# GpSimd makes the tile rows of one column in four in the first sort of a graph and expert layer

### Which function is being tuned?

```python
# x: 6250 x 256; src, dst: 100000 edges between the 6250 nodes
xn = layernorm(x)
def conv(x, W, b, src, dst):                       # mean over a node's edges
    msgs = (x @ W.T + b)[src]
    return segment_sum(msgs, dst) / max(segment_sum(1, dst), 1)
inputs = concat([conv(xn, W_in, b_in, src, dst), conv(xn, W_out, b_out, dst, src)])
x = x + gru_cell(inputs, xn) + linear_attention(xn)   # gates of 3 * 256; 8 heads
x = x + experts(layernorm(x))                         # 8 experts of 256-512-256, the best 2 of each node
```

### Which lines change?

GpSimd makes the tile row of slot 1 in the first sort with one comparison for each of the 100 columns concerned; VectorE skips that row too, and TensorE waits for GpSimd's semaphore before it uses the row. `gate_pool.wait` is a wait that is followed by an increment of a semaphore that nobody waits for. The later sorts are as before.

```diff
 ACT_SLOT = 3
+POOL_SLOT = 1
 R_RING = 4
...
         R = DenseSort(nc, ctx, s, "e", EP, CC, NBLK, ETILES, BINS_COUNTED * RING * COUNT_ROUNDS,
-                 BINS_MERGED * RING * MERGE_ROUNDS, 1, CC, R_RING, UNIT, (ACT_SLOT,))
+                 BINS_MERGED * RING * MERGE_ROUNDS, 1, CC, R_RING, UNIT, (ACT_SLOT, POOL_SLOT))
...
             nc.gpsimd.memset(acc[:, half:], 0.0).then_inc(cleared, 1)
+            pool.wait_ge(R.slots_ok, 1)
+            for i in range(CC // R_RING):
+                g = i * R_RING + POOL_SLOT
+                T.gate_pool.wait(pool, R.helpers[POOL_SLOT], i * R_RING + R_RING)
+                T.gate_pool.wait(pool, R.hot_used, g + 1)
+                nc.gpsimd.tensor_scalar(R.to_tile[0:EP, POOL_SLOT, 0, :], T.ramp16[0:EP, 0:ETILES], R.col[0:EP, g:g + 1],
+                                        None, ALU.is_equal).then_inc(R.helpers[POOL_SLOT], R_RING)
             for ch in range(NCH - 1):
                 G.gathers(nc, pool, A, ch)
```

### What does the profiler show before the change?

How to read it: one execution, slowest core, us unless ns; L and a number is a source line. 1 busy time by engine, 2 the same in 40 slices (tenths; PEclk the granted TensorE clock), 3 DMA queues, 4 the chain that set the end, 5 groups by cost and what they waited for, 6 DMA issues and landing times. The chain is left out here.

```text
span 3709.3 us, 81214 instructions
## 1 busy us (share of the span) xinstructions
PE 2808.6 (76%) x14287; PEld 1788.4 (48%) x14288; DVE 2518.1 (68%) x6554; ACT 1748.0 (47%) x4026; POOL 2052.8 (55%) x1999
## 2 busy tenths in 40 slices
PE   3558987777777777777777776777759999279984
PEld 3312114444434443434443435665547778179984
DVE  5379997888877888877888873333326774954442
ACT  1104554555553555554555555555553333146662
POOL 1020005677775677775677767666663330458884
PEclk9769998999998999998999998888959996579997
DMA  6100005677765677765677768888875553324445
GB/s 208 43 9 0 0 0 154 176 201 200 201 187 148 170 200 200 200 191 152 173 201 201 201 185 252 280 259 269 272 218 164 168 168 105 102 53 74 75 72 113
DMA packets 219149, 579.18 MB, mean 156 GB/s; under 512 B 36485, under 2 KB 80211, under 8 KB 218448
## 3 DMA queue, kind: packets, MB, share of 16 engines
q0 software_dynamic: 148192, 446.07, 45.4%
q1 hardware_dynamic: 56496, 90.64, 7.5%
q10 hardware_dynamic: 14400, 41.79, 3.0%
HBM read 512.21 MB, written 72.51 MB: 158 GB/s over the span
## 5 line engine op out<-in xcount | busy, mean ns | idle before, releaser
L950 POOL DMA_INDIRECT rows<-split_rows,other x1568 | 1549.5, 988 | 1013.4 <-issue 404.3
L958 ACT ACTIVATE apart<-ramp,minus 128x128 f32<-128x128 f32 x1952 | 677.1, 394 | 949.8 <-PE gps L988 928.5
L986 PE MATMUL gps<-rows,hot 128*128 x1952 | 653.9, 352 | 484.7 <-SPq L934 237.6
L712 PE MATMUL e_pp<-e_to_tile,e_to_slot 125*128 125x488 f16 x3200 | 841.3, 376 | 25.2 <-DVE e_to_tile L637 11.1
L986 PEld LDWEIGHTS gps<-rows,hot 128*128 128x128 f32 x1952 | 395.1, 202 | 855.0 <-issue 849.8
L973 DVE TENSOR_TENSOR acc<-acc,gps 128x258 f32 x976 | 413.0, 423 | 573.2 <-PE gps L988 543.2
L630 DVE SCALAR_TENSOR_TENSOR e_to_slot<-ramp,e_colsum,e_parts 125x256 f16<-125x256 f16 x1600 | 756.7, 479 | 2.4 <-DVE e_before L620 1.9
L988 PE MATMUL gps<-rows,hot 128*128 x1952 | 559.9, 302 | 0.0
L637 DVE TENSOR_SCALAR e_to_tile<-ramp,e_before 125x488 f16<-125x488 f16 x1500 | 541.9, 361 | 0.0
L962 ACT ACTIVATE hot<-apart,g_one 128x256 fp32r<-128x256 f32 x976 | 496.2, 508 | 31.6
L712 PEld LDWEIGHTS e_pp<-e_to_tile,e_to_slot 125*128 125x128 f16 x3200 | 213.6, 98 | 391.0 <-DVE e_to_tile L637 248.0
(11 more groups left out here) (347 smaller groups left out, 4575.9 us busy)
## 6 DMA issues: line engine op xcount, KB each, us to landing
rows<-split_rows,other POOLq DMA_INDIRECT x1568
pre_rows<-bpre ACTq DMA_DIRECT2D x49, 512.0 KB, 4.6
upre<-pre_rows SPq DMA_DIRECT2D x49, 512.0 KB, 3.7
split_rows<-both SPq DMA_DIRECT2D x49, 257.0 KB, 3.3
bparts<-split_rows ACTq DMA_DIRECT2D x49, 257.0 KB, 6.5
uparts<-split_rows SPq DMA_DIRECT2D x49, 257.0 KB, 3.7
raw<-in_w_dram SPq DMA_DIRECT2D x16, 512.0 KB, 4.7
x_rows<-acc SPq DMA_DIRECT2D x49, 128.0 KB, 1.7
```

What stands on the lines that cost most here:

```text
L712: last = self.nc.tensor.matmul(R.pp[q][:, 0:R.tiles], R.to_slot[0:m, k, j, q, :], R.to_tile[0:m, k, j, :], start=False, stop=False)
L950: nc.gpsimd.indirect_dma_start(out=self.rows[:, at:at + SPLIT].bitcast(F32), out_offset=None, in_=A.split_dram[:, :], in_offset=bass.Indir ...
L958: last = nc.scalar.activation(self.apart[:, q % 2, g, :], T.ramp32[:, :], ACT.Square, bias=self.minus[:, ch % 2, bass.ds(t, 1)])
L986: nc.tensor.matmul(self.ps[:, q % 2, 0:ACOLS], w, self.rows[:, bass.ds(at + g * SPLIT, ACOLS)], start=g == 0, stop=False)
```

### What were the times without the change?

| | before |
|---|---|
| median of 3 runs | 3712.26 us (3708.16 to 3717.02) |
| profiled execution, own time | 3711.03 us |
| its span | 3709.3 us |
| VectorE busy over the span | 2518.1 us (68%) |
| TensorE busy over the span | 2808.6 us (76%) |
| ScalarE busy over the span | 1748.0 us (47%) |
| GpSimd busy over the span | 2052.8 us (55%) |
| spread of the first sort | 309 to 545 us of the span |

### Faster or slower?

The edit cost 0.73% of the run time.

| | before | after |
|---|---|---|
| median | 3710.21 us (3706.81 to 3717.02, 4 runs) | 3742.53 us (3735.73 to 3745.28, 4 runs) |
| ratio to before | | 1.0073 (95% interval 1.0053 to 1.0093) |
| profiled execution, its span | 3709.3 us | 3734.0 us |
| first spread, from its first slot row to the first instruction behind it | 309.24 to 546.04, 236.8 us | 304.83 to 579.34, 274.5 us |

The kernel is slower by 20 to 35 us. The profiled spread is longer by 37.7 us, more than the kernel as a whole: in this one pair of profiles the spread began 4.4 us earlier and what lies behind it was 8.6 us shorter (3154.7 against 3163.3 us). Runs of one kernel differ by up to 18 us here. That part was not followed up.

A forecast was written before the change was run, and what follows sets the result against it. VectorE was taken to bound the first spread. In each four columns 0.26 us saved and 0.58 us lost turn 2.35 into 2.67 us; 100 times 0.32 us is 32 us slower: 3744 us, range 3712 to 3785 us.

The forecast's parts named there:

- VectorE bounds the spread, and a tile row less is worth 26 us: First spread: VectorE is busy for 235.41 of 236.00 us; 100 tile rows of 0.26 us fewer save 26 us.
- GpSimd's comparison takes 0.6 to 0.8 us, priced by its cast of 0.59 us: First spread: GpSimd's comparison with a scalar per partition takes 0.6 to 0.8 us, from a cast's 0.59 us for 488 elements.
- The wait for GpSimd's row is covered by three other columns and costs nothing more: First spread: three other columns cover the wait for GpSimd's row, so it adds nothing.
- VectorE stands still for nearly the whole GpSimd instruction: First spread: GpSimd holds up both kinds of VectorE instruction for its length less about 0.2 us, as in another stage.
- The predicted loss of 0.45 to 0.7 us: First spread: VectorE time lost beside GpSimd in each four columns, with a little added for changing over.
- the predicted 0.58 us: First spread: likeliest VectorE loss beside GpSimd in each four columns, where 0.26 us is saved.
- A lower TensorE clock could add 20 us: First spread: at the looser pace TensorE's clock could be lower and add some 20 us.
- The strongest way to the other side, VectorE keeping most of 26 us: First spread: GpSimd holds up only tile rows, or under 0.2 us; 3690 us; chance of faster by over 0.2%: 0.14.

### Why the prediction came out right in its time and wrong in its reason

The prediction said 3744 us and the time is 3742.5 us, but the sum arrived there by terms that did not hold; that the two times agree so closely is luck.

**The main cause of the slowdown is a circle between GpSimd and TensorE.** GpSimd has one buffer for its tile row, so it may begin a row only when TensorE has read the one before, and TensorE can't go on without the row. The comparison takes 1.88 us, and 0.85 us pass from its end, over TensorE's two matmuls, until the next begins: 2.73 us for four columns (once round the ring of four slots), where they had taken 2.35 at VectorE's pace. With a second buffer and the same instructions four columns took 2.43 us and the kernel was back at its time of before (ratio 1.0004, 0.9991 to 1.0017, against 1.0073 with the change). So 0.30 of the 2.73 us, 30 us over the hundred rounds, are the circle. The rest adds up to almost nothing: VectorE is spared 0.26 us in each round and, beside GpSimd, loses 0.34, so 2.35 - 0.26 + 0.34 + 0.30 = 2.73 us.

- *VectorE bounds the spread, and a tile row less is worth 26 us.* The first half held: before, it was busy for 235.41 of 236.00 us. The 26 us were not to be had in any of the kernels tried, since VectorE also pays for GpSimd's work.
- *GpSimd's comparison takes 0.6 to 0.8 us, priced by its cast of 0.59 us.* This term was mis-sized: alone, with VectorE idle, it took 1.50 us, 2.5 ns for each of 488 elements against the cast's 0.83 ns, and in the spread, beside VectorE, 1.88 us. A like shape on the same engine isn't the same price when the operation is another one.
- *The wait for GpSimd's row is covered by three other columns and costs nothing more.* This is the step that failed. By estimate it would have been right for a comparison of 0.7 us: 0.7 and the measured 0.85 us are less than the 2.09 us that VectorE was to take. With 1.88 us it is the path: TensorE's matmuls waited for GpSimd in 99 of the hundred rounds, 89 us in total.
- *VectorE stands still for nearly the whole GpSimd instruction.* The direction was right, the share wrong. With GpSimd's rows made but not read by anybody (3755.86 us, ratio 1.0120), VectorE lost 0.51 us for a comparison of 1.88 us; with the second buffer 0.34 us for one of 2.13 us. The predicted loss of 0.45 to 0.7 us was near this only because a length less than half as long was taken with a share three to five times too large; and the predicted 0.58 us happens to be near the 0.34 us of this loss and the 0.30 us of the circle together. The Trainium skill (page "SBUF — State Buffer", section "SBUF: two separate sides") says that the port pair which the two engines share is an exclusive lock: GpSimd's instruction, or a VectorE instruction that is in a two-port mode or has two inputs in SBUF (against a GpSimd instruction that reads SBUF), holds it for its whole length, whichever starts first, and the other blocks fully. The subtractions in the token sort of this kernel agree (a VectorE instruction on 98 elements took 2.27 us beside one of 2.34 us). The comparisons do not: 0.34 to 0.51 us were lost of 1.88 to 2.13, and slot rows, which have two inputs in SBUF, ran at their usual pace within a comparison, which reads SBUF (one in 0.47 us at 450.26, inside the comparison from 449.16 to 451.04, in the kernel whose rows nobody read).
- *A lower TensorE clock could add 20 us.* It didn't happen: the granted clock in the spread is 0.99 of the upper level, 2.4 GHz, before and after. No row shows what the 20 us were taken from.
- *The strongest way to the other side, VectorE keeping most of 26 us,* did not come even without the circle: with the second buffer four columns still took 2.43 us, 0.08 more than before.

What stays open: why a comparison on GpSimd holds VectorE up for a sixth to a quarter of its length where a subtraction does so for nearly all of it; which engine sets the pace of 2.43 us with the second buffer, since VectorE is busy throughout and GpSimd, with 2.13 us and 0.30 us until it begins again, has no slack either; and why the profiled execution made up some of the spread's 38 us later on.

### What carries over to other kernels?

When an engine helps with one buffer, add up its circle first (its instruction, the reader's work, and the semaphores between) and hold it against the pace without the help: here 1.88 + 0.85 us against 2.35 us, and a second buffer took the circle off the path. Price the helper's instruction by a run of that very operation, since a cast of like shape took 0.59 us where this took 1.50. And count what the helper takes from the engine it relieves: VectorE was spared 0.26 us and paid 0.34, so even with the second buffer the kernel wins nothing.

### What did the runs show of the hardware?

- A comparison with one scalar for each partition on GpSimd (125 x 488, 16-bit in and out) takes 1.50 us alone, 0.89 us for 244 and 0.59 us for 122 elements. The Trainium skill (page "GPSIMD Engine Reference", section "Engine selection") says that elementwise operations with one input run at roughly line rate on GpSimd. The casts of this kernel took 0.83 ns for an element, the comparison 2.5 ns; VectorE makes the very same row in 0.35 us, less than a quarter of the 1.50. So for the comparison the measurement does not bear the page out.
- Beside a busy VectorE the same comparison takes 1.88 us in most rounds, and 2.13 us in the kernel with the second buffer, where GpSimd begins the next one 0.30 us behind the last.
- What VectorE loses to one comparison is not fixed: 0.34, 0.35 and 0.51 us in the three kernels that had it, on a slot row in one and on tile rows in the others.
